# A graph layer's gather: five chunks per layer instead of four fetched row by row by ScalarE, at other places and another rate

## The chip, the cores and the metric

The kernel runs on one core of a Trainium2 chip. The metric is the device time of one execution in microseconds, the median of several runs.

## The reference

```python
edge_index = jnp.stack([src, dst])
# two relational graph layers over N=2500 nodes, E=40000 edges, D=256, R=8 types
def _rgcn_layer(x, W, self_w, b, src, dst, edge_type, num_nodes):
    xW = jnp.einsum('ni,rio->rno', x, W)
    msg = xW[edge_type, src]
    agg = jax.ops.segment_sum(msg, dst, num_segments=num_nodes)
    return agg + x @ self_w + b
h = relu(_rgcn_layer(layernorm(x), W1, self_w1, b1, ...))
x = x + _rgcn_layer(h, W2, self_w2, b2, ...)
# then a top-1 mixture of 8 experts (256 -> 1024 -> 256), capacity 1.25
x = x + ffn(layernorm(x))
```

## The kernel before

The edges, sorted by destination, are worked in 313 chunks of 128 for each of the two graph layers. For a chunk the 128 source rows of `table[l]` (1 KB each) are brought to the chip, and TensorE multiplies them with a one-hot matrix (`hot`, made by VectorE), which sums the rows by type and destination; VectorE adds the result to `accum`. Most chunks are brought by one indirect DMA of GpSimd each (L515), into a ring of 20 buffers; five chunks of each layer (`SINGLE`) are fetched row by row by SyncE's queue and four (`BY_ACT`) by ScalarE's, each row with a DMA of its own. Between the chunks TensorE applies the relation weights to finished blocks of 128 nodes, and ScalarE, in program order with its row fetches, evicts, clears and turns these blocks; each of those operations waits for TensorE or VectorE, so ScalarE's position in its loop over `u` follows theirs. In layer 2, ScalarE, VectorE and TensorE also route the finished nodes to experts in four batches (square root and exponentials on ScalarE), the first three within the loop over the chunks. After layer 2 come the experts.

Of the kernel before, what the change touches and what calls it, by code (L numbers as in the profile page):

```python
# [15 lines left out]
P = 128  # L16
# [26 lines left out]


SINGLE = (58, 118, 178, 238, 298)
BY_ACT = (77, 151, 225, 299)
GATHERED = tuple(c for c in range(CHUNKS) if c not in SINGLE + BY_ACT)
PLACE = {c: n for n, c in enumerate(GATHERED)}
INDICES = 32
AT_ONCE = 2  # L50


GROUP_CHUNKS = RING
# [32 lines left out]
def turn_after(b):  # L86
    return max(2, b * PER_BLOCK - 8)
# [13 lines left out]
def finish_after(b):  # L101
    return closes(b) + PER_BLOCK


def added_after(b):
    return finish_after(b) + 2


def batch_at(j):
    return added_after(BATCHES[j][1] - 1)  # L110
# [27 lines left out]
def build(nc, io, out):  # L138
    with ExitStack() as ctx:
# [63 lines left out]
        with nc.sbuf_tensor("until_experts", [128, FT * D], F32) as until_experts:  # L203
# [5 lines left out]
        at = 5 * D  # L209
        act_src = until_experts[:, at:at + len(BY_ACT) * INDICES].bitcast(I32)\  # L210
            .rearrange("p (i n) -> p i n", n=INDICES)
        at += len(BY_ACT) * INDICES
        single_src = until_experts[:, at:at + len(SINGLE) * INDICES].bitcast(I32)\
# [137 lines left out]
        def _(sp):  # L351
# [41 lines left out]

            for i, c in enumerate(BY_ACT):
                sp.dma_start(act_src[0:P:INDICES, i, :], io["src"][c * P:(c + 1) * P].rearrange("(a e) -> a e", e=INDICES))\
# [19 lines left out]

            sp.wait_ge(single_src_in, (len(SINGLE) + len(BY_ACT)) * 16)
            sp.wait_ge(L[0]["table_in"], 6 * 16)
# [163 lines left out]
        def _(act):  # L581
# [41 lines left out]
            def take_turned(S, b, nth=0):  # L623

                act.wait_ge(S["turned"], nth * NK + b + 1)
                if nth or b >= 2:
                    act.wait_ge(S["self_done"], nth * NK + b - 1)
                nc.scalar.activation(turned_rows[:, b % 2, :, :], turned_bank[0], ACT.Copy).then_inc(S["cols_in"], 1)  # L628

            def relu_rows(S, b, nth=0):  # L630

                act.wait_ge(S["w_done"], nth * NK + b + 1)
                nc.scalar.activation(f_rows[:, b, :], block_sum[b % len(block_sum)], ACT.Relu).then_inc(S["evicted"], 1)  # L633
                if not nth:
                    act.wait_ge(S["evicted"], b + 1)
                    act.dma_start(block_rows(table[1], b), f_rows[0:rows_of(b), b, :]).then_inc(L[1]["table_in"], 16)

            def send_rows(b):

                act.wait_ge(L[1]["evicted"], b + 1)  # L640
                act.dma_start(block_rows(out, b), x_rows[0:rows_of(b), b, :]).then_inc(over_out, 16)

            def clear(S, b):

                act.wait_ge(S["w_done"], b + 1)
                nc.scalar.activation(accum[:, :, :, held(b)].rearrange("c h r n -> c (h r) n"),  # L646
                                     zeros[:, None, 0:P].to_broadcast([128, H * R, P]), ACT.Copy)\
                    .then_inc(S["zeroed"], 1)

            def square_root(j, nth=0):  # L650
                k0, k1 = BATCHES[j]
                act.wait_ge(var2_ready, nth * len(BATCHES) + j + 1)
                nc.scalar.activation(norms[:, 1, 3, k0:k1], norms[:, 1, 2, k0:k1], ACT.Sqrt).then_inc(std2_ready, 1)

            def take_x(k, nth=0):

                act.wait_ge(x_turned, nth * NK + k + 1)
                if nth or k >= 2:
                    act.wait_ge(gate_used, nth * NK + k - 1)
                nc.scalar.activation(turned_x[:, k % 2, :, :], turned_bank[1], ACT.Copy).then_inc(x_taken, 1)  # L660
# [14 lines left out]
            def split_w1(e):  # L675

                act.wait_ge(w1_in, e * 16 + 16)
                nc.scalar.activation(w1_parts[0][:, :], w_raw[:, 0:2048], ACT.Copy).then_inc(w1_hi, 1)

            registers = [act.alloc_register(f"act_row{i}") for i in range(INDICES)]  # L680

            def fetch_rows(l, i, p0):

                if p0 == 0:
                    act.wait_ge(L[l]["table_in"], (6 if l == 0 else NK) * 16)
                    if i >= 2:
                        act.wait_ge(L[l]["summed"], BY_ACT[i - 2] + 1)
                if p0 % INDICES == 0:
                    act.load(registers, act_src[p0:p0 + 1, i, :])
                for p in range(p0, p0 + AT_ONCE):  # L690
                    row = act.snap(registers[p % INDICES], min_val=0, max_val=N - 1)
                    act.dma_start(act_single[p:p + 1, i % 2, :], table[l][bass.ds(row, 1), :])\
                       .then_inc(act_single_in[i % 2], 16)

            act.wait_ge(single_src_in, (len(SINGLE) + len(BY_ACT)) * 16)
            for l in range(2):
                S, F = L[l], again[l]
                for u in range(CHUNKS):
                    for i, c in enumerate(BY_ACT):
                        first = BY_ACT[i - 1] + 2 if i else 4  # L700
                        if 0 <= u - first < P // AT_ONCE:
                            fetch_rows(l, i, (u - first) * AT_ONCE)
                    for b in range(NK):
                        if u == turn_after(b):
                            take_turned(S, b)
                        if u == finish_after(b):
                            if l == 0:
                                relu_rows(S, b)
                            if l == 0 or b < NK - HELD:
                                clear(S, b)  # L710
                    for b in range(NK - 2) if l == 1 else ():
                        if u == finish_after(b) + 3:
                            send_rows(b)
                    if l == 1 and u == 60:
                        split_w1(0)
                    for k in range(NK - 2) if l == 1 else ():
                        if u == added_after(k) + 1:
                            take_x(k)
                    for j in EARLY_BATCHES if l == 1 else ():
                        if u == batch_at(j) + 2:  # L720
                            square_root(j)
                        if u == routing_chunk(j, NORM_STEPS + 2):
                            exponentials(j)
                for b in range(NK - 2, NK):
                    if l == 0:
                        relu_rows(S, b)
                        clear(S, b)
                if l == 1:
                    route(LATE_BATCH)
                    for b in range(NK - 2, NK):  # L730
                        send_rows(b)

                passes = passes_of(act)
                with act.If(passes > 1):
                    with act.Fori(1, passes) as k:
                        act.wait_ge(F["pass_copied"], k)
                        act.dma_start(agg[bass.ds((k - 1) * WIN, WIN), :], pass_sums).then_inc(F["agg_in"], 16)
                    act.wait_ge(F["agg_in"], 16 + WINDOW_PASSES * 16)

                    act.wait_ge(S["summed"], (WINDOW_PASSES + 1) * CHUNKS)  # L740
                    act.wait_ge(L[1]["table_in"], NK * 16)
                    for i in range(2):
                        act.wait_ge(single_in[i], fetched(SINGLE, 1, i))
                    if l == 1:
                        act.wait_ge(over_out, NK * 16)
                    for to, at in ((ring, agg), (f_rows, table[l]), (x_rows, io["x"]))[:2 + l]:
                        act.dma_start(to[:, 0:NK - 1, :], node_rows(at, 0, NK - 1)).then_inc(F["back_in"], 16)
                        act.dma_start(to[0:LAST, NK - 1, :], block_rows(at, NK - 1)).then_inc(F["back_in"], 16)
                    for b in range(NK):
                        take_turned(S, b, 1)  # L750
                        if l == 0:
                            relu_rows(S, b, 1)
                    for b in range(NK):
                        act.wait_ge(S["evicted"], NK + b + 1)
                        to, at = ((table[1], f_rows), (out, x_rows))[l]
                        act.dma_start(block_rows(to, b), at[0:rows_of(b), b, :]).then_inc(F["rows_out"], 16)
                    if l == 1:
                        for j in range(len(BATCHES)):
                            route(j, 1)
# [752 lines left out]
```

## Time and profile before

| | us |
|---|---|
| median of 3 runs | 1021.31 (1020.65 to 1021.4) |
| the profiled execution, its own time | 1018.99 |
| its span in the profile | 1017.2 |
| TensorE matmul busy | 883.7 (87%) |
| TensorE weight load busy | 779.4 (77%) |
| GpSimd busy | 643.3 (63%) |
| VectorE busy | 591.7 (58%) |
| ScalarE busy | 220.4 (22%) |
| mean granted TensorE clock | 0.942 |

Busy times are those of one profiled execution and overlap each other. DMA-issuing instructions of ScalarE and SyncE are not counted as busy. PE is TensorE, DVE VectorE, ACT ScalarE, POOL GpSimd; "q" behind a name is the engine's queue. Layer 1's gathers run from 31.7 us to about 412 us, layer 2's to about 811 us.

### The profile page before, as it was taken

What the parts mean: (1) busy time and instruction counts of PE and PEld (TensorE: products, weight loads), DVE (VectorE), ACT (ScalarE), POOL (GpSimd) and SP (SyncE); (2) the same over time, 40 slices, a digit from 0 to 9 for tenths busy, and PEclk for the clock granted to TensorE, in tenths of its full rate; (3) what the DMA queues carried; (4) which work ended last, traced back from release to release, by engine and by line L of the source; (5) the groups of instructions that cost most, each with busy time, mean ns of one, the idle gap of its engine ahead of it and who ended that gap; (6) DMA issues with size and microseconds to landing.
All of it is one profiled execution on the core that took longest, in us unless ns stands there. A gap on an engine that the chain in (4) does not pass through costs nothing.

```text
span 1017.2 us, 23496 instructions
## 1 busy us (share of the span) xinstructions
PE 883.7 (87%) x5268; PEld 779.4 (77%) x5268; DVE 591.7 (58%) x1747; ACT 220.4 (22%) x324; POOL 643.3 (63%) x687
## 2 busy tenths in 40 slices
PE   1598798988989989789899889999899968999994
PEld 1476696877867778667778778888789868999994
DVE  6745364554654545245555466666665743789996
ACT  4001021111111111200111111112121213566562
POOL 3577777777777777277777777777777751022133
PEclk9989799999999999978999879999799988999997
DMA  8434546445446443133534445444444332654640
GB/s 262 129 109 132 177 119 192 123 113 147 122 121 223 122 144 111 52 109 109 154 108 118 145 113 151 118 119 116 116 117 114 116 135 79 179 166 134 199 126 25
DMA packets 75658, 133.86 MB, mean 132 GB/s; under 512 B 19243, under 2 KB 51016, under 8 KB 75511
## 3 DMA queue, kind: packets, MB, share of 16 engines
q0 software_dynamic: 32400, 84.73, 29.1%
q1 hardware_dynamic: 35084, 40.89, 13.1%
q10 hardware_dynamic: 8027, 6.66, 2.1%
q8 instruction: 46, 0.75, 0.3%
q14 instruction: 101, 0.83, 0.3%
HBM read 113.10 MB, written 22.48 MB: 133 GB/s over the span
## 4 chain that ended last, share of the span: by engine, by line
PE 58%; POOL 13%; DMA 11%; issue 10%; DVE 5%; DVEq 2%; ACT 0%; SPq 0%; POOLq 0%; ACTq 0%
PE bank L842 19%; PE bank L876 17%; POOL ring L515 12%; DMA ring<-table,src_rows 10%; PE bank L1021 5%; PE bank L1022 4%; PE bank L1023 4%; PE bank L863 2%; DVE accum L1231 2%; PE bank L1017 1%; DMA rows<-in_x 1%; PE bank L865 1%; DVEq L1364 1%; PE bank L1045 1%; PE bank L854 1%
## 5 line engine op out<-in xcount | busy, mean ns | idle before, releaser
L515 POOL DMA_INDIRECT ring<-table,src_rows x608 | 577.8, 950 | 210.3 <-issue 192.0
L842 PEld LDWEIGHTS bank<-hot,ring 128*128 128x128 f32 x2432 | 361.3, 203 | 138.7 <-DMA ring<-table,src_rows 88.7
L842 PE MATMUL bank<-hot,ring 128*128 128x112 f32 x2432 | 395.1, 292 | 73.7 <-DMA ring<-table,src_rows 52.7
L1231 DVE TENSOR_TENSOR accum<-bank,accum 128x224 f32 x626 | 245.1, 391 | 346.6 <-PE bank L842 325.9
L876 PE MATMUL bank<-weights,accum 128*128 128x256 f32 x1280 | 379.6, 395 | 0.0
L876 PEld LDWEIGHTS bank<-weights,accum 128*128 128x128 f32 x1280 | 210.6, 197 | 7.3
L1227 DVE TENSOR_SCALAR hot<-key_iota,key 128x112 f32<-128x112 f32 x626 | 181.2, 292 | 0.1
L566 POOL DMA_INDIRECT out<-y_out,slot_info x32 | 35.9, 1121 | 134.4 <-DVE y_out L1446 127.4
L646 ACT ACTIVATE accum<-empty_rows 128x2048 f32<-128x2048 f32 x37 | 70.8, 1913 | 212.6 <-PE bank L876 203.7
L633 ACT ACTIVATE rows<-bank 128x256 f32<-128x256 f32 x20 | 7.7, 384 | 242.4 <-PE bank L876 228.9
L628 ACT ACTIVATE turned_rows<-bank 128x256 f32<-128x256 f32 x40 | 15.3, 383 | 146.4 <-PE bank L854 139.9
L1021 PE MATMUL bank<-slot_hi,w_hi 128*128 128x392 f32 x128 | 43.8, 342 | 1.3 <-DVE slot_lo L1452 1.3
L1021 PE MATMUL bank<-mid_hi,w_hi 128*128 128x392 f32 x128 | 44.4, 347 | 0.0
L1022 PE MATMUL bank<-slot_lo,w_hi 128*128 128x392 f32 x128 | 43.6, 341 | 0.0
L1022 PE MATMUL bank<-mid_lo,w_hi 128*128 128x392 f32 x128 | 43.6, 341 | 0.0
L1023 PE MATMUL bank<-slot_hi,w_lo 128*128 128x392 f32 x128 | 43.6, 340 | 0.0
L1023 PE MATMUL bank<-mid_hi,w_lo 128*128 128x392 f32 x128 | 43.5, 340 | 0.0
L863 PE MATMUL bank<-weights,turned_rows 128*128 128x256 f32 x160 | 42.8, 391 | 0.0
L771 ACT ACTIVATE mid_full<-bank,bias_cols 128x392 f32<-128x392 f32 x64 | 37.6, 588 | 20.9 <-PE bank L1023 20.9
L863 PEld LDWEIGHTS bank<-weights,turned_rows 128*128 128x128 f32 x160 | 31.2, 197 | 4.2
L1462 DVE TENSOR_TENSOR mid_lo<-mid_full,mid_hi 128x784 fp32r<-128x784 f32 x32 | 31.2, 976 | 2.4
L552 POOL DMA_INDIRECT dispatched<-rows,slot_to x20 | 19.9, 995 | 12.9 <-DVEq L1320 7.1
(177 smaller groups left out, 661.1 us busy)
## 6 DMA issues: line engine op xcount, KB each, us to landing
until_experts<-table SPq DMA_DIRECT2D x1280, 1.0 KB
until_experts<-table ACTq DMA_DIRECT2D x1024, 1.0 KB
w_raw<-in_L_ffn_w SPq DMA_DIRECT2D x16, 1024.0 KB, 7.6
ring<-table,src_rows POOLq DMA_INDIRECT x608, 3.0
dispatched<-empty_rows SPq DMA_DIRECT2D x16, 393.5 KB
weights<-in_L_gnn_W SPq DMA_DIRECT2D x4, 1024.0 KB, 7.6
slot_rows<-dispatched SPq DMA_DIRECT2D x8, 392.0 KB
slot_res<-dispatched SPq DMA_DIRECT2D x8, 392.0 KB
```

Of the source, the lines that this page charges most:

```text
L515: pool.indirect_dma_start(ring[:, q, :], None, table[l], bass.IndirectOffsetOnAxis(ap=src_rows[:, c:c + 1], axis=0),).then_inc(L[l]["slot" ...
L566: pool.indirect_dma_start(out, bass.IndirectOffsetOnAxis(ap=slot_info[v][:, j, 0:1], axis=0), y_out[v][:, j, :], None, bounds_check=N - 1, ...
L646: nc.scalar.activation(accum[:, :, :, held(b)].rearrange("c h r n -> c (h r) n"), zeros[:, None, 0:P].to_broadcast([128, H * R, P]), ACT.C ...
L771: nc.scalar.activation(mid_full[:, t, :], bank[t % 2][:, 0:SLOTS], ACT.Relu, bias=bias_cols[:, bass.ds(e * FT + t, 1)]).then_inc(mid_out, 1)
L842: last = nc.tensor.matmul(chunk_sum[c % SUMS][:, h, :], rows_in[:, h * 128:(h + 1) * 128], hot[:, c % HOTS, :], start=True, stop=True)
L863: nc.tensor.matmul(block_sum[b % len(block_sum)], turned_rows[:, b % 2, h, :], weights[l][:, h, R, :], start=(h == 0), stop=False)
L876: ins = nc.tensor.matmul(block_sum[b % len(block_sum)], accum[:, h, r, held(b)], weights[l][:, h, r, :], start=False, stop=(w == W_STEPS - 1))
L1021: nc.tensor.matmul(to, hi, x_hi, start=first, stop=False)
L1022: nc.tensor.matmul(to, hi, x_lo, start=False, stop=False)
L1023: return nc.tensor.matmul(to, lo, x_hi, start=False, stop=last)
L1227: V.tensor_scalar(hot[:, u % HOTS, :], key_iota[:, :], key[:, bass.ds(column, 1)], None, ALU.is_equal).then_inc(S["hot"], 1)
L1231: return V.tensor_tensor(at, chunk_sum[u % SUMS].rearrange("c h (r n) -> c h r n", r=R), at, ALU.add)
```

## The change

ScalarE fetches chunks 64, 124, 184, 244 and 304 row by row, instead of 77, 151, 225 and 299. The list of chunks that GpSimd gathers has one entry less in each layer, 303 instead of 304. The 128 rows of a chunk were issued two at each step of ScalarE's loop, over 64 steps, ending nine chunks or more ahead of the use of the chunk; they are now spread over 57 steps, two or three at each, and the last step lies two chunks ahead of the use (four for the first chunk). The two buffers and the semaphores are as before.

```diff
 SINGLE = (58, 118, 178, 238, 298)
-BY_ACT = (77, 151, 225, 299)
+BY_ACT = (64, 124, 184, 244, 304)
 INDICES = 32
-AT_ONCE = 2
+SPREAD = 57
...
-            def fetch_rows(l, i, p0):
+            def fetch_rows(l, i, p0, p1):
 
                 if p0 == 0:
                     act.wait_ge(L[l]["table_in"], (6 if l == 0 else NK) * 16)
                     if i >= 2:
                         act.wait_ge(L[l]["summed"], BY_ACT[i - 2] + 1)
-                if p0 % INDICES == 0:
-                    act.load(registers, act_src[p0:p0 + 1, i, :])
-                for p in range(p0, p0 + AT_ONCE):
+                for p in range(p0, p1):
+                    if p % INDICES == 0:
+                        act.load(registers, act_src[p:p + 1, i, :])
                     row = act.snap(registers[p % INDICES], min_val=0, max_val=N - 1)
                     act.dma_start(act_single[p:p + 1, i % 2, :], table[l][bass.ds(row, 1), :])\
                        .then_inc(act_single_in[i % 2], 16)
...
                 for u in range(CHUNKS):
                     for i, c in enumerate(BY_ACT):
                         first = BY_ACT[i - 1] + 2 if i else 4
-                        if 0 <= u - first < P // AT_ONCE:
-                            fetch_rows(l, i, (u - first) * AT_ONCE)
+                        if 0 <= u - first < SPREAD:
+                            fetch_rows(l, i, (u - first) * P // SPREAD, (u - first + 1) * P // SPREAD)
```

## Rows read from the trace of the kernel before

**Rows 1.** The page's group of the gathers, and the gathers' landing times.

```profile
L515 POOL DMA_INDIRECT ring<-table,src_rows x608 | 577.8, 950 | 210.3 <-issue 192.0
...
DMA to landing us min/median/max: 2.7/3.0/8.4
```

**Rows 2.** Chain of waits, whole span: start us, us, what.

```profile
407.83 0.95 POOL ring L515
...
692.60 3.33 DMA ring<-table,src_rows
709.81 1.94 DVEq L1363
```

**Rows 3.** Timelines of ScalarE and of all engines: start us, us, what.

```profile
259.98 3.03 ACTq L692 DMA_DIRECT2D until_experts<-table  x8
...
805.27 0.24 ACT L665 ACTIVATE lg<-lg 128x40 f32<-128x40 f32 x1 [4.57 <-DVE lg L1274]
...
805.82 0.59 PE L842 MATMUL bank<-hot,ring 128*128 128x112 f32 x4
```

## The prediction

> Inside a layer GpSimd sets the pace: a gather takes 0.95 us and the engine idles 0.32 us (192.0 over 608) before the next, 1.27 us per gathered chunk, and it hardly ever waits for a free ring slot [rows 1]. TensorE is nearly as full, so what a saved gather is worth depends on which of the two ends the layer.
>
> The change takes one gather out of each layer. Layer 1 ends on gathers: the chain of waits still runs through one at 407.83 us [rows 2], so the full 1.27 us should come off. In layer 2 the last long gather transfer of the chain is at 692.60 us [rows 2], near chunk 213; from there TensorE and VectorE carry the chain. By that chunk the new list has left out six gathers and the old one five, so another 1.27 us comes off. Sum of gains: 2.5 us.
>
> Against it stands chunk 304 in layer 2. Its last three rows are issued after the exponentials of the third routing batch, whose wait holds ScalarE's queue until 805.27 us [rows 3]. Eight row fetches take 3.03 us to issue, 0.38 us each, so the last leaves near 806.4 us. A gather lands 2.7 us after its issue at best [rows 1]; if one row needs between 2 and 2.7 us, the chunk is ready at 808.4 to 809.1 us, where TensorE began it at 805.82 us [rows 3]. That is a stall of 2.6 to 3.3 us on a chain that has no slack there, about 2.8 us. The smaller stalls at chunks 124 and 184, behind the square root and the clearing, should be absorbed, as TensorE waits for gathers again after them. Sum: -2.5 + 2.8 = +0.3 us.
>
> The strongest way to the other side, clearly faster: the rows land early enough, or TensorE regains the stall before layer 2 ends, so that the 2.5 us stay and the time is 1018.8 us.
>
> I predict 1021.6 us, range 1018.8 to 1023.8 us: faster by over 0.2% 0.22, within 0.2% 0.56, slower 0.22.

## The result and the profile after

The changed kernel takes 1036.88 us (median of 4 runs, 1032.71 to 1042.41) against 1021.36 us before: ratio 1.0156, 95% interval 1.0133 to 1.018. It is 1.6% slower, outside the forecast range. Its profiled execution took 1034.88 us, with a span of 1033.1 us against 1017.2 us.

The page's part on the chain that ended last, by engine, first of the kernel before, then of the changed kernel:

```profile
PE 58%; POOL 13%; DMA 11%; issue 10%; DVE 5%; DVEq 2%; ACT 0%; SPq 0%; POOLq 0%; ACTq 0%
```

```profile
PE 40%; ACTq 16%; issue 14%; POOL 13%; DMA 8%; DVE 5%; DVEq 2%; ACT 1%; SPq 0%; POOLq 0%
```

ScalarE's queue had no part in the chain and now makes up 16% of it: the end hangs on instructions that ScalarE issues.

The gathers of the changed kernel, which answer to [rows 1] (group line of the page, then us from issue to landing):

```profile
L515 POOL DMA_INDIRECT ring<-table,src_rows x606 | 576.8, 952 | 215.5 <-issue 196.6
...
DMA to landing us min/median/max: 2.7/3.0/6.2
```

Two gathers fewer, each as long as before in the mean (952 against 950 ns), and the same median landing time: nothing here shows that the additional row DMAs slow the gathers. The time is on TensorE. Its waits in the changed kernel (engine line waited for: us in total, times, longest us):

```profile
PE bank L842 <- DMA ring<-table,src_rows: 35.7, 44, 6.4
PE bank L842 <- DVE accum L1231: 19.0, 22, 2.4
PE bank L842 <- DMA until_experts<-table: 15.8, 7, 3.7
...
PE bank L854 <- ACT turned_x L660: 7.3, 4, 3.5
...
PE bank L863 <- ACT turned_rows L628: 2.8, 3, 1.8
```

and in the kernel before, where neither fetched rows nor ScalarE's turned blocks are waited for by these lines:

```profile
PE bank L842 <- DMA ring<-table,src_rows: 52.7, 55, 6.5
PE bank L842 <- DVE accum L1231: 15.0, 18, 2.4
```

TensorE waits 15.8 us for the rows that ScalarE fetched and 7.3 + 2.8 us for blocks that ScalarE copies, 25.9 us in all. It waits 17.0 us less for gathers, 4.0 us more for VectorE's additions, and is busy 2.1 us longer (885.8 against 883.7): +15.0 us, of the 15.9 us by which the span grew.

Why does ScalarE come late? Its waits in the changed kernel, then in the kernel before (same columns):

```profile
ACT rows L633 <- PE bank L876: 142.9, 12, 18.8
...
ACT rows L633 <- issue: 105.1, 8, 15.6
...
ACT accum L646 <- issue: 71.3, 6, 13.2
```

```profile
ACT rows L633 <- PE bank L876: 228.9, 19, 17.3
ACT accum L646 <- PE bank L876: 203.7, 17, 17.6
...
ACT rows L633 <- PE bank L842: 13.5, 1, 13.5
```

L633 evicts a finished block, 20 times in layer 1. Before, every eviction was released by TensorE: ScalarE stood ready. Now 8 of 20 were released by nothing but the instructions ahead of them in ScalarE's own queue ("issue"). In layer 2 L646 clears a block 17 times: before, TensorE released all of them, now nothing but the queue released 6. That queue in layer 1, changed kernel (timeline of ScalarE: start us, us, engine line, count, idle before):

```profile
205.08 0.38 ACT L633 ACTIVATE rows<-bank 128x256 f32<-128x256 f32 x1 [18.80 <-PE bank L876]
...
209.74 13.41 ACTq L692 DMA_DIRECT2D until_experts<-table  x27
223.20 0.39 ACT L633 ACTIVATE rows<-bank 128x256 f32<-128x256 f32 x1 [13.22 <-issue]
...
224.19 3.42 ACTq L692 DMA_DIRECT2D until_experts<-table  x9
227.71 0.39 ACT L628 ACTIVATE turned_rows<-bank 128x256 f32<-128x256 f32 x1 [1.75 <-issue]
227.85 13.87 ACTq L692 DMA_DIRECT2D until_experts<-table  x27
241.77 0.38 ACT L633 ACTIVATE rows<-bank 128x256 f32<-128x256 f32 x1 [13.68 <-issue]
```

The DMA issues follow each other without a gap: 36 rows per 16 chunks at 0.40 us from start to start, a register load of 2.24 us (the median of ScalarE's), then the eviction and the copies. From eviction to eviction that is 18.12 us (205.08 to 223.20 us) and 18.57 us (to 241.77 us) for 16 chunks. In the kernel before TensorE needed 16.83 us for such 16 chunks when it was catching up (evictions at 182.72 and 199.55 us). ScalarE no longer keeps that pace.

What answers to [rows 2] and [rows 3] (chain of waits: start us, us, what; then the timeline of ScalarE and TensorE):

```profile
722.57 1.93 DVEq L1363
```

This entry of the third routing batch comes 12.76 us later than its counterpart at 709.81 us in the kernel before.

```profile
818.42 0.24 ACT L665 ACTIVATE lg<-lg 128x40 f32<-128x40 f32 x1 [1.08 <-DVE lg L1274]
...
820.76 0.70 PE L842 MATMUL bank<-hot,until_experts 128*128 128x112 f32 x4 [1.65 <-DMA until_experts<-table]
```

Chunk 304 of layer 2 did wait behind the exponentials, for 1.65 us. But other chunks waited too, two more of layer 2 (124 and 184, by 1.68 and 1.75 us) and four of layer 1 (timeline of TensorE, layer 1: chunks 124, 184, 244 and 304):

```profile
191.53 0.70 PE L842 MATMUL bank<-hot,until_experts 128*128 128x112 f32 x4 [2.83 <-DMA until_experts<-table]
...
263.84 0.70 PE L842 MATMUL bank<-hot,until_experts 128*128 128x112 f32 x4 [3.74 <-DMA until_experts<-table]
...
339.84 1.20 PE L842 MATMUL bank<-hot,until_experts 128*128 128x112 f32 x4 [3.01 <-DMA until_experts<-table]
...
409.10 0.70 PE L842 MATMUL bank<-hot,until_experts 128*128 128x112 f32 x4 [1.15 <-DMA until_experts<-table]
```

### The profile page after: what moved, and what is told of

Read it like the earlier page. It is cut to its first block, busy times and chain, and to the rows that moved or that the text cites. A ratio compares the mean times of both kernels' runs of the same rounds, so it can differ in the third digit from the quotient of the medians.

```text
span 1033.1 us, 24273 instructions
## 1 busy us (share of the span) xinstructions
PE 885.8 (86%) x5268; PEld 784.2 (76%) x5268; DVE 593.3 (57%) x1747; ACT 220.5 (21%) x324; POOL 642.8 (62%) x685
## 3 DMA queue, kind: packets, MB, share of 16 engines
q10 hardware_dynamic: 8539, 6.92, 2.1%
## 4 chain that ended last, share of the span: by engine, by line
PE 40%; ACTq 16%; issue 14%; POOL 13%; DMA 8%; DVE 5%; DVEq 2%; ACT 1%; SPq 0%; POOLq 0%
POOL ring L515 12%; ACTq L692 11%; PE bank L842 11%; PE bank L876 10%; DMA ring<-table,src_rows 5%; PE bank L1021 4%; PE bank L1022 4%; PE bank L1023 4%; ACTq L690 3%; ACTq L691 2%; DVE accum L1231 2%; DMA until_experts<-table 2%; PE bank L863 1%; PE bank L1017 1%; DMA rows<-in_x 1%
## 5 line engine op out<-in xcount | busy, mean ns | idle before, releaser
L842 PEld LDWEIGHTS bank<-hot,ring 128*128 128x128 f32 x2424 | 365.3, 205 | 117.7 <-DMA ring<-table,src_rows 60.7
L842 PE MATMUL bank<-hot,ring 128*128 128x112 f32 x2424 | 392.5, 293 | 60.5 <-DMA ring<-table,src_rows 35.7
L1227 DVE TENSOR_SCALAR hot<-key_iota,key 128x112 f32<-128x112 f32 x626 | 183.6, 296 | 0.1
L646 ACT ACTIVATE accum<-empty_rows 128x2048 f32<-128x2048 f32 x37 | 70.8, 1913 | 218.0 <-PE bank L876 137.7
L633 ACT ACTIVATE rows<-bank 128x256 f32<-128x256 f32 x20 | 7.7, 385 | 248.0 <-PE bank L876 142.9
```

Of the source, the lines that this page charges most:

```text
L842: last = nc.tensor.matmul(chunk_sum[c % SUMS][:, h, :], rows_in[:, h * 128:(h + 1) * 128], hot[:, c % HOTS, :], start=True, stop=True)
L1227: V.tensor_scalar(hot[:, u % HOTS, :], key_iota[:, :], key[:, bass.ds(column, 1)], None, ALU.is_equal).then_inc(S["hot"], 1)
```

## The experiments

Each ratio is to runs of the kernel before that were taken beside the run: 1020.0 us for the first four, 1021.6 us for the last two.

Theory A: ScalarE's queue is full, so everything it does comes late. Theory B: only the last rows come late, because two chunks are too short a lead.

### Same rate, fetched six steps earlier

```diff
-                        first = BY_ACT[i - 1] + 2 if i else 4
+                        first = BY_ACT[i - 1] - 4 if i else 4
```

> The change, with the row fetches of chunks 124, 184, 244 and 304 moved six loop steps earlier: same number of rows, same rate, same register loads, but the last rows are issued eight chunks ahead of their use instead of two. Theory A (ScalarE's queue is full: 36 rows at 0.40 us, about two register loads' worth of 2.24 us in some blocks and one in the others, and the evictions, take 17.8 to 19.4 us per 16 chunks, where TensorE needed 17.5 us before, so whatever ScalarE does comes late): the waits for fetched rows shrink, but TensorE then waits for ScalarE's turned blocks instead, and the time stays clearly above the kernel before, 1026 to 1036 us. Theory B (the margin of two chunks is too short, so only the last rows come late): the loss goes, 1018 to 1022 us.

Measured: 1020.78 us, ratio to the kernel before 1.0012 (0.9998 to 1.0026). Theory B's number. But ScalarE was as late as in the change (waits of ScalarE, then of TensorE):

```profile
ACT rows L633 <- issue: 132.8, 10, 15.0
```

```profile
PE bank L842 <- DMA ring<-table,src_rows: 39.3, 44, 6.3
...
PE bank L854 <- ACT turned_x L660: 6.3, 5, 2.2
...
PE bank L863 <- ACT turned_rows L628: 3.9, 2, 3.7
```

10 of 20 evictions came out of a busy queue, and TensorE waited 10.2 us for ScalarE's copies, none for rows; the gather waits fell by 13.4 us, so those waits replaced others. A full queue alone does not cost the time.

### Four chunks, short lead, lower rate

```diff
-BY_ACT = (64, 124, 184, 244, 304)
+BY_ACT = (77, 151, 225, 299)
-SPREAD = 57
+SPREAD = 71
```

> The new spread fetch with the four old chunks 77, 151, 225 and 299: 128 rows over 71 steps, the last step two chunks ahead of the use (three for the first chunk). Row rate 1.8 per step instead of 2.25, lead as short as in the change. Theory A (ScalarE's queue full): the queue has room again, the time is that of the kernel before, 1020 to 1024 us. Theory B (short margin): eight chunks of the two layers still come late, 1030 to 1036 us.

Measured: 1023.68 us, ratio 1.0041 (1.0028 to 1.0053). Theory A's number, against B: the short lead at 1.8 rows a step costs 0.4%, a quarter of the loss. TensorE waited 2.6 us for rows, and all evictions were released by TensorE:

```profile
ACT rows L633 <- PE bank L876: 238.7, 20, 19.4
```

### Half as many row DMAs

```diff
-                    act.dma_start(act_single[p:p + 1, i % 2, :], table[l][bass.ds(row, 1), :])\
-                       .then_inc(act_single_in[i % 2], 16)
+                    if p % 2 == 0:
+                        act.dma_start(act_single[p:p + 2, i % 2, :], table[l][bass.ds(row, 1), :].to_broadcast([2, D]))\
+                           .then_inc(act_single_in[i % 2], 32)
```

> The change with half as many row DMAs: each DMA brings one row into two partitions, so half of the rows of the five chunks are copies of their neighbour's and the result is not the reference's; same bytes, same places, same two-chunk lead, same register loads. Theory A (ScalarE's queue full): 64 rows of 0.40 us, 25 us per chunk, come off the queue, and the gain of the two gathers taken away may show, 1017 to 1021.5 us. Theory B (short margin): the last step still waits behind the same clearing, square root and exponentials, so most of the loss stays, 1027 to 1036 us.

Measured: 1020.03 us, ratio 1.0001 (0.9989 to 1.0014). Theory A's number: same five chunks, same two-chunk lead, same loads, and the loss is gone with half the issues. All evictions were on time again (243.8 us of waiting for TensorE, all 20). The bytes and the DMA packets were those of the change (8539 packets on queue q10 in both, 8027 in the kernel before), so it was the issuing that cost, and not the transfers. The two saved gathers show no gain.

### Each register load twice

```diff
                     act.load(registers, act_src[p0:p0 + 1, i, :])
+                    act.load(registers, act_src[p0:p0 + 1, i, :])
```

> The kernel before with every register load of ScalarE's row fetch issued twice: 32 more loads of 2.24 us on ScalarE's queue, 72 us in all, nothing else changed; rows still end nine chunks or more ahead of their use. Theory A (ScalarE's queue full): a block of 16 chunks now asks about 2.4 us more of the queue than before, which brings it to the 18 to 19 us of the change, so the time rises to 1027 to 1042 us. Theory B (short margin): the margin of nine chunks holds, 1020 to 1023 us.

Measured: 1020.5 us, ratio 1.0008 (0.9997 to 1.0019). It says nothing on either theory: its trace holds the same number of loads as the kernel before, 32 (tile view: engine line, count, ns min/median/max, first and last start us),

```profile
L690 ACTq TENSOR_LOAD <-until_experts x32: 1972/2240/4965, 41.4 to 771.4; - x32
```

so by the trace the second load of each pair was not in the program that ran.

### Four chunks at the full rate, with rests

Neither theory stands alone, so two more: C, the delay is carried from chunk to chunk because the queue never rests; D, rate and lead together make each chunk late by itself.

```diff
-BY_ACT = (64, 124, 184, 244, 304)
+BY_ACT = (77, 151, 225, 299)
...
-                        first = BY_ACT[i - 1] + 2 if i else 4
+                        first = c - 1 - SPREAD
```

> The four old chunks 77, 151, 225 and 299 at the full rate of the change, 128 rows over 57 steps, the last step two chunks ahead of the use, so that 17 chunks without a row fetch lie between one chunk's fetch and the next. Theory C (ScalarE's delay is carried along: with five chunks its queue never rests, so each chunk begins late and ends later): with rests the delay is worked off, the loss stays small, 1021 to 1026 us. Theory D (57 steps of this rate ending two chunks ahead make each chunk late by itself, rests or not): eight late chunks instead of ten, 1029 to 1035 us.

Measured: 1033.47 us, ratio 1.0111 (1.0087 to 1.0134). Theory D. Same chunks and nearly the same lead as the run at 1.8 rows a step; raising the rate to 2.25 takes the loss from 0.4% to 1.1%.

```profile
PE bank L842 <- DMA until_experts<-table: 10.8, 6, 2.9
PE bank L854 <- ACT turned_x L660: 5.2, 5, 2.2
```

### Three steps earlier

```diff
-                        first = BY_ACT[i - 1] + 2 if i else 4
+                        first = BY_ACT[i - 1] - 1 if i else 4
```

> The change with the fetches of chunks 124, 184, 244 and 304 moved three loop steps earlier instead of six: the last rows are issued five chunks ahead of their use. The longest wait of TensorE for fetched rows in the changed kernel is 3.7 us; three chunks are about 3.7 us of GpSimd's pace. If the loss is no more than those rows' lateness, it goes nearly in full, 1019 to 1024 us; if ScalarE's delay keeps growing when no wait for rows sends it on, part stays, 1025 to 1032 us.

Measured: 1031.69 us, ratio 1.0093 (1.0072 to 1.0114); the profiled execution, with a span of 1034.7 us, lies above that median. Part stays, although rows are waited for only once, for 1.0 us. What stays is the second way in which ScalarE's lateness reaches TensorE, and there a register load does harm (timeline of ScalarE, then of TensorE):

```profile
626.95 6.80 ACTq L692 DMA_DIRECT2D until_experts<-table  x7
633.79 0.38 ACTq L641 DMA_DIRECT2D out<-rows  x1
634.27 0.38 ACT L660 ACTIVATE turned_x<-bank 128x256 f32<-128x256 f32 x1 [5.56 <-issue]
```

```profile
634.80 0.66 PE L854 MATMUL bank<-ident,rows 128*128 128x128 f32 x2 [4.33 <-ACT turned_x L660]
```

Seven rows take 2.62 us to issue elsewhere; here 6.80 us, as a load of 2.35 us lies among them and two of the rows took 0.72 and 1.32 us to issue instead of 0.23 us. TensorE stands for 4.33 us until the copy is made.

### The account of TensorE

From each trace, us; the last columns compare with the kernel before, the sum being the changes of the four columns ahead of it. Waits of 0.8 us for ScalarE at L888 and L896, the same in every trace, are left out.

| | waits for ScalarE (rows + copies) | for gathers | for VectorE's additions | busy | sum of changes | span |
|---|---|---|---|---|---|---|
| before | 0 | 52.7 | 15.0 | 883.7 | | |
| the change | 15.8 + 10.1 | 35.7 | 19.0 | 885.8 | +15.0 | +15.9 |
| six steps earlier | 0 + 10.2 | 39.3 | 18.7 | 884.9 | +1.7 | +2.4 |
| three steps earlier | 1.0 + 9.6 | 54.4 | 17.9 | 887.3 | +18.8 | +17.5 |
| four, 2.25 rows a step | 10.8 + 5.2 | 44.7 | 18.0 | 888.7 | +16.0 | +14.7 |
| four, 1.8 rows a step | 2.6 + 1.6 | 48.4 | 17.2 | 885.6 | +4.0 | +5.1 |
| half the DMAs | 1.3 + 0.9 | 48.1 | 16.9 | 884.1 | -0.1 | +1.0 |

The two layers differ. From its first to its last chunk on TensorE, layer 1 took 383.1 us in the changed kernel against 380.4 us before, and layer 2 took 398.5 against 386.0 us: most of the loss lies in layer 2. Layer 1 had 13.5 us of waits for ScalarE and 10.8 us less of waits for gathers. Layer 2 had 12.4 us of waits for ScalarE (5.1 for rows, 7.3 for copies), only 6.1 us less for gathers, 2.3 us more for VectorE's additions, and TensorE was busy 2.9 us longer (357.2 against 354.2).

## Why the prediction was wrong

The main cause: ScalarE's queue, which fetches the rows, was asked for more than it can issue at TensorE's pace, and with only two chunks of lead (the last rows of a chunk issued two chunks ahead of its use) its lateness fell on TensorE. A row costs 0.40 us of that queue; at 128 rows over 57 loop steps (2.25 a step, a step being a chunk), with register loads of 2.24 us and the evictions, ScalarE needed 18.1 to 18.6 us per 16 chunks where its queue ran without a gap, while TensorE, catching up, needed 16.8 us before. In the changed kernel TensorE waits 15.8 us for fetched rows and 10.1 us for blocks that ScalarE copies, none of which it did before, and saves 17.0 us of waits for gathers. Halving the number of row DMAs (one DMA filling two partitions with one row), all else kept, took the loss away: 1020.03 us, ratio 1.0001 (0.9989 to 1.0014).

Point by point, of what the prediction held:

- One stall, of 2.6 to 3.3 us, was to come at chunk 304 of layer 2, behind the exponentials. The stall is there, but 1.65 us long: the chunk's last row landed 1.36 us after its issue (the chain of waits, at 819.36 us), where 2 to 2.7 us were assumed.
- The smaller stalls of layer 2, at chunks 124 and 184, were to be absorbed, as TensorE waits for gathers again after them. This step failed, and it carries the miss: every wait for ScalarE but the one was put at nothing. The prediction priced single operations in front of the last rows and never added up what ScalarE's queue does between two of its waits; the 0.38 us a row was in hand, and 36 rows, a load and the evictions make up 18 us. Seven of the ten chunks came late, by up to 3.74 us. Layer 1 did absorb most of it: 13.5 us of waits for ScalarE met 10.8 us less of waits for gathers, and the layer, from its first to its last chunk on TensorE, took 2.7 us longer (383.1 against 380.4). Layer 2 did not: 12.4 us of waits for ScalarE met 6.1 us less for gathers, and with 2.3 us more of waits for VectorE and 2.9 us more of busy TensorE the layer took 12.4 us longer (398.5 against 386.0). To win such waits back TensorE must run 16 chunks in less than ScalarE now takes; that this is why layer 2 could not is argued, no run shows it by itself.
- The sum also left out that the same queue, in program order, makes the copies that TensorE's turns and products wait for. Of the 12.4 us in layer 2 these copies make up 7.3 us. With the fetch moved three steps earlier, rows were waited for only once, 1.0 us, and 0.9% (0.7 to 1.1%) of loss stayed, with 9.6 us of waits for such copies.
- Each saved gather was to take 1.27 us off a layer, 2.5 us in all. (The price is a little high: the 192.0 us of idle time behind it hold the 17.24 us between the layers; the pause before most gathers is 0.30 us.) No such gain was seen: in the run with half the row DMAs, free of the loss and with the same two gathers fewer, the ratio's interval leaves at most 0.11%, 1.1 us. That run still waited 2.2 us for ScalarE, behind which some gain may hide. The prediction took an entry of the chain of waits at 407.83 us for the end of layer 1. That chain ran along GpSimd's own order into an unexplained idle time. The timelines of the kernel before at that place, GpSimd then TensorE (start us, us, engine line), show who ended the layer:

```profile
411.58 0.95 POOL L515 DMA_INDIRECT ring<-table,src_rows  x1 [0.30 <-issue]
429.77 0.94 POOL L515 DMA_INDIRECT ring<-table,src_rows  x1 [17.24 <-issue]
```

```profile
417.77 0.59 PE L842 MATMUL bank<-hot,ring 128*128 128x112 f32 x4
```

  The last gather was issued at 411.58 us and, at the median of 3.0 us, landed near 414.6 us; TensorE took it up at 417.77 us, without having stood idle (its last wait for a gather in layer 1 ended at 396.87 us). Layer 1 ended on TensorE, and not on a gather. In the run with half the row DMAs GpSimd issued that layer's last gather 0.98 us earlier (410.60 us), and TensorE took up the last chunk 0.93 us later:

```profile
418.70 0.59 PE L843 MATMUL bank<-hot,ring 128*128 128x112 f32 x4
```

  Layer 2 took 386.2 us on TensorE against 386.0 us. Single executions do not settle a microsecond, though: with the fetch six steps earlier, layer 1 was 1.4 us shorter (379.1 us). So no gain shows in the time, and whether a gather less is worth anything stays open.

Rate and lead had to come together. Four chunks at 1.8 rows a step with the short lead lost 0.41% (0.28 to 0.53%); the same four at 2.25 rows a step lost 1.11% (0.87 to 1.34%); five at 2.25 rows with eight chunks of lead lost 0.12% (-0.02 to 0.26%), although ScalarE ran as late as in the change. There the waits for ScalarE, 10.2 us, came with 13.4 us less of waits for gathers; with five chunks of lead as much waiting, 10.6 us, came on top of gather waits that had not fallen. In part the layers explain it: with five chunks of lead 15.9 of the 17.5 us by which the span grew lie in layer 2, where TensorE, for the same matmuls, was busy 9.7 us longer than before (363.9 against 354.2), against 2.8 us longer with eight chunks of lead. From 585 to 680 us, the stretch with its longest wait for a copy (4.33 us), the granted clock was 0.87, against 0.95 with eight chunks of lead and before. The register load that falls between the clearing of a block and that copy is part of it, by the trace, but no run moved that load alone, so why the waits fall so differently is not settled.

The Trainium skill, page "DMA: Bandwidth & Descriptors", section "Issuing engines are not separate DMA queues", says that starting DMAs from several engines saves only the sequencer's time to initiate them, "which is usually small relative to the DMA itself". Here it was not small: the last row of chunk 304 landed 1.36 us after its issue, and a row's issue takes 0.40 us from start to start, so that 128 rows of 1 KB are 51 us of ScalarE's queue per chunk. That time, and not the transfers, was the limit: with half the issues and the same bytes the loss was gone.

## What to carry to other kernels

Before work is moved to an engine that looks idle (ScalarE was 22% busy), add up its queue between two waits: DMA issues and register loads are not counted as busy and still held back what stood behind them here. When an engine both feeds and serves the critical one in program order, what counts is its time per block against the critical engine's fastest pace, not against the average. And an entry in the chain of waits that leads into unexplained idle time is no proof of who ended a stage; look whether the other engine stood idle there.

## What the runs showed of the hardware

- ScalarE's sequencer issues DMAs while its own activation still runs: in the kernel before, the clearing of a block from 259.83 us on takes 1.91 us, and row DMAs are issued from 259.98 us. So the run time of a clearing is not added to that of the rows behind it.
- After a wait of 3.50 us TensorE ran some matmuls at the lower of its two clock levels (timeline of TensorE, changed kernel: start us, us, engine line):

```profile
706.52 0.61 PE L876 MATMUL bank<-weights,accum 128*128 128x256 f32 x2
710.64 0.41 PE L854 MATMUL bank<-ident,rows 128*128 128x128 f32 x2 [3.50 <-ACT turned_x L660]
...
713.40 1.09 PE L876 MATMUL bank<-weights,accum 128*128 128x256 f32 x2
...
716.06 0.61 PE L876 MATMUL bank<-weights,accum 128*128 128x256 f32 x2
```

  The pair of matmuls takes 1.09 us instead of 0.61 us, until about 715 us; the granted clock from 705 to 720 us was 0.89. The Trainium skill, page "TensorE: Matmul & The Clock Gate", section "What's actually happening", gives two states, 1.2 and 2.4 GHz; the trace agrees, with 1.09 us at the lower and 0.61 us at the higher. In the changed kernel it is a small term: TensorE's busy time grew by 2.1 us in all.
